# Identity transposes at the head left out, small operations and added zeros at new places, in an eight-core Mamba and feed-forward kernel

### What does this kernel compute?

```python
x = x + layernorm(mamba(layernorm(x)))        # x: (4, 1024, 256), 4 layers
x = x + layernorm(ffn(layernorm(x)))          # 256 -> 1024 (gated) -> 1024 -> 1024 -> 256

def mamba_mixer(x, ...):                      # E = 512 channels, 16 states
    xi, z = split(x @ ipw.T)
    u = silu(causal_conv4(xi) + cb)
    dt_in, Bm, C = split(u @ xpw.T)
    dt = softplus(dt_in @ dtw.T + dtb)
    def step(h, inp):
        h = exp(dt_t[..., None] * A) * h + (dt_t * u_t)[..., None] * B_t[:, None, :]
        return h, einsum('ben,bn->be', h, C_t)
    ...
    return ((y + u * Dp) * silu(z)) @ opw.T
```

### What does the change do?

The 78 transposes of the identity ahead of the first real work on TensorE are left out. In the four tables of places many small operations move by a quarter step to a few steps. `WARM_AT` gets 30 added zeros in each full stage where it had 6, and 44 in the last where it had 32. On GpSimd the root mean square of the last stage comes after step 2 instead of step 1 (`ROOT_BEHIND`). In the state-only stage, in which no sum is in progress, `add_zeros` issues nothing. No operation that computes anything is added or removed.

```diff
@@ -61,58 +61,58 @@
 
 
 TENSOR_AT = {
-    "full": {"norm": 4.5, "x0": 4.75, "x1": 5.25, "x2": 5.75, "x3": 6, "conv0": 7, "conv1": 7.25, "xdb": 9, "dt0": 9,
-             "dt1": 9, "dt2": 9, "dt3": 9, "z0": 11.75, "z1": 12.25, "dtT0": 13.75, "z2": 14, "z3": 17.5,
+    "full": {"norm": 4.5, "x0": 4.75, "x1": 5.25, "x2": 5.5, "x3": 6.25, "conv0": 7, "conv1": 7.75, "xdb": 9,
+             "dt0": 9, "dt1": 9, "dt2": 9, "dt3": 9, "z0": 12, "z1": 12.25, "dtT0": 13.5, "z2": 14, "z3": 17.5,
              "dtT1": 19.5, "dtT2": 22.5, "dtT3": 26.25},
-    "states": {"norm": 3, "x0": 3.5, "x1": 4.75, "x2": 5.25, "x3": 5.5, "conv0": 6.5, "conv1": 6.75, "xdb": 8.5,
-               "dt0": 9, "dt1": 9, "dt2": 9, "dt3": 9, "dtT0": 11.25, "dtT1": 15, "dtT2": 20.25, "dtT3": 25.25},
-    "last": {"norm": 5.75, "x0": 6.5, "x1": 6.5, "x2": 7.25, "x3": 8, "conv0": 8.25, "conv1": 8.75, "xdb": 10.5,
-             "dt0": 10.5, "dt1": 10.75, "dt2": 10.75, "dt3": 10.75, "z0": 11.75, "z1": 12.25, "z2": 12.75, "dtT0": 14,
-             "low": 15.75, "dtT1": 16.25, "z3": 17.75, "dtT2": 21, "dtT3": 24.75},
-    "first": {"z0": 16, "z1": 16.5, "dtT1": 17.5, "z2": 17.5, "z3": 19, "dtT2": 21.25, "dtT3": 27},
-    "output": {"back0": 9.75, "back1": 11.5, "back2": 14.75, "sum": 16.25, "back3": 16.75, "out0": 17.25,
-               "out1": 17.75},
-    "output_last": {"back0": 5.75, "back1": 8.75, "back2": 13, "part1": 13.75, "part0": 14},
-    "output_states": {"back0": 10.25, "back1": 12.25, "back2": 14.75, "sum": 16.5, "back3": 16.75, "out0": 17,
+    "states": {"norm": 3, "x0": 4, "x1": 4.75, "x2": 5.25, "x3": 5.5, "conv0": 6.5, "conv1": 6.75, "xdb": 8.5,
+               "dt0": 9, "dt1": 9, "dt2": 9, "dt3": 9, "dtT0": 11.25, "dtT1": 14.25, "dtT2": 20.25, "dtT3": 25.5},
+    "last": {"norm": 5.75, "x0": 6.5, "x1": 6.5, "x2": 7.25, "x3": 8, "conv0": 8.25, "conv1": 9.25, "xdb": 10.5,
+             "dt0": 10.5, "dt1": 10.75, "dt2": 10.75, "dt3": 10.75, "z0": 11.25, "z1": 12.25, "z2": 13.5,
+             "dtT0": 13.75, "low": 15.25, "z3": 17.75, "dtT1": 18, "dtT2": 21.5, "dtT3": 24.75},
+    "first": {"z0": 16, "z1": 17, "dtT1": 17.5, "z2": 17.5, "z3": 18.75, "dtT2": 20.25, "dtT3": 26.5},
+    "output": {"back0": 9.25, "back1": 11.75, "back2": 15, "sum": 16.25, "back3": 17, "out0": 17.25, "out1": 17.75},
+    "output_last": {"back0": 5.75, "back1": 8.75, "back2": 13, "part0": 13.75, "part1": 14.5},
+    "output_states": {"back0": 9.25, "back1": 13.5, "back2": 15.5, "sum": 16.75, "back3": 16.75, "out0": 17,
                       "out1": 18}}
 SCALAR_AT = {
-    "full": {"squares": 2.25, "normalise": 2.5, "hnT": 4.75, "x0": 4.75, "x1": 5.75, "x2": 6.5, "x3": 6.5,
-             "conv0": 7.5, "conv1": 8.75, "silu": 8.75, "xdb": 9.25, "dt0": 9.75, "dt1": 9.75, "dt2": 9.75,
-             "dt3": 9.75, "exp0": 9.75, "exp1": 9.75, "ln0": 11.25, "ln1": 12, "skip0": 12, "skip1": 12, "skip2": 12,
-             "skip3": 12, "z0": 12.25, "z1": 13.5, "dtT0": 13.75, "z2": 17, "z3": 18.75, "dtT1": 19.5, "dtT2": 23,
+    "full": {"squares": 2.25, "normalise": 2.5, "hnT": 4.75, "x0": 4.75, "x1": 5.75, "x2": 6.25, "x3": 6.5,
+             "conv0": 7.5, "conv1": 8.25, "silu": 8.75, "xdb": 9.25, "dt0": 9.75, "dt1": 9.75, "dt2": 9.75,
+             "dt3": 9.75, "exp0": 9.75, "exp1": 9.75, "ln0": 11.5, "ln1": 12, "skip0": 12, "skip1": 12, "skip2": 12,
+             "skip3": 12, "z0": 12.25, "z1": 13.5, "dtT0": 13.75, "z2": 16, "z3": 18.75, "dtT1": 19.5, "dtT2": 23,
              "dtT3": 26.75},
-    "states": {"squares": 2.25, "normalise": 2.75, "hnT": 2.75, "x0": 5.5, "x1": 5.75, "x2": 6.5, "x3": 6.5,
-               "conv0": 6.75, "conv1": 7.75, "silu": 8.5, "xdb": 9.5, "dt0": 9.75, "dt1": 9.75, "dt2": 9.75,
-               "dt3": 9.75, "exp0": 9.75, "exp1": 10, "ln0": 11, "ln1": 11, "skip0": 12, "skip1": 12, "skip2": 12,
-               "skip3": 13, "dtT0": 14.25, "dtT1": 15, "dtT2": 20.25, "dtT3": 27.25},
-    "last": {"low0": 2, "squares": 2.5, "low1": 2.5, "low2": 4.25, "low3": 4.25, "normalise": 4.5, "low4": 6,
-             "hnT": 6, "low5": 6.5, "x0": 7.25, "x1": 7.25, "x2": 7.75, "low6": 7.75, "x3": 8.25, "conv0": 9,
-             "low7": 9, "conv1": 10, "silu": 10.25, "low8": 10.25, "low9": 10.75, "low10": 11, "xdb": 11.5,
+    "states": {"squares": 2.75, "normalise": 2.75, "hnT": 2.75, "x0": 5, "x1": 5, "x2": 6.5, "x3": 6.5, "conv0": 6.75,
+               "conv1": 7.75, "silu": 8.5, "xdb": 8.75, "dt0": 9.75, "dt1": 9.75, "dt2": 9.75, "dt3": 9.75,
+               "exp0": 9.75, "exp1": 10, "ln0": 11, "ln1": 11, "skip0": 12, "skip1": 12, "skip2": 12.75,
+               "skip3": 12.75, "dtT0": 13.5, "dtT1": 14.25, "dtT2": 20.75, "dtT3": 27.25},
+    "last": {"low0": 2.25, "squares": 2.5, "low1": 2.5, "low2": 4.25, "low3": 4.25, "normalise": 5.25, "low4": 6,
+             "hnT": 6.25, "low5": 6.5, "x0": 7.25, "x1": 7.25, "x2": 7.75, "low6": 7.75, "x3": 8.25, "conv0": 9,
+             "low7": 9, "conv1": 10, "silu": 10.25, "low8": 10.75, "low9": 10.75, "low10": 11, "xdb": 11.5,
              "dt0": 12.25, "dt1": 12.25, "dt2": 12.25, "dt3": 12.25, "exp0": 12.25, "exp1": 12.25, "ln0": 12.25,
-             "ln1": 12.5, "z0": 13.25, "skip0": 13.5, "z1": 13.75, "dtT0": 15.25, "skip1": 15.5, "skip2": 15.5,
-             "skip3": 15.5, "z2": 16.25, "z3": 17.5, "dtT1": 18, "dtT2": 22.25, "dtT3": 26.25},
-    "first": {"z0": 16.25, "z1": 16.5, "ln1": 16.75, "skip1": 17.25, "skip2": 18, "z2": 18.25, "dtT1": 19,
-              "skip3": 19, "z3": 20.5, "dtT2": 21.5, "dtT3": 26.5},
-    "output": {"silu_z": 1, "y0": 5.25, "y1": 11.75, "y2": 15.5, "y3": 16.25},
-    "output_last": {"silu_z": 2, "y0": 4.75, "y1": 9.25, "y2": 12.25},
-    "output_states": {"y0": 5, "y1": 11, "y2": 14.25, "y3": 17.25}}
+             "ln1": 13.25, "z0": 13.25, "z1": 13.75, "skip0": 14.5, "dtT0": 14.75, "skip1": 15, "skip2": 15.5,
+             "skip3": 15.5, "z2": 16.25, "z3": 17.5, "dtT1": 18, "dtT2": 22.75, "dtT3": 26.75},
+    "first": {"z0": 16, "z1": 16, "ln1": 16.75, "skip1": 17.25, "z2": 17.75, "skip2": 18, "dtT1": 19, "skip3": 19.75,
+              "z3": 20.5, "dtT2": 20.5, "dtT3": 26.25},
+    "output": {"silu_z": 1.75, "y0": 8, "y1": 11.25, "y2": 15.5, "y3": 17},
+    "output_last": {"silu_z": 4.25, "y0": 4.75, "y1": 9.25, "y2": 12.25},
+    "output_states": {"y0": 4, "y1": 12.5, "y2": 14, "y3": 16.75}}
 VECTOR_AT = {
-    "full": {"convolve": 6.75, "rest0": 10.25, "rest1": 10.5, "sum0": 11.5, "sum1": 12.5, "dtu0": 12.5, "dtu1": 12.5,
+    "full": {"convolve": 7, "rest0": 10.25, "rest1": 10.5, "sum0": 11.5, "sum1": 12.5, "dtu0": 12.5, "dtu1": 12.5,
              "dtu2": 12.5, "dtu3": 12.5},
-    "states": {"convolve": 7, "rest0": 10.5, "rest1": 10.5, "sum0": 12.5, "sum1": 12.5, "dtu0": 12.5, "dtu1": 12.5,
+    "states": {"convolve": 6.75, "rest0": 10.5, "rest1": 10.5, "sum0": 12.5, "sum1": 12.5, "dtu0": 12.5, "dtu1": 12.5,
                "dtu2": 12.5, "dtu3": 12.5},
     "last": {"convolve": 8.25, "rest0": 12.5, "sum0": 13, "rest1": 13.25, "sum1": 13.25, "dtu0": 13.25, "dtu1": 13.25,
-             "dtu2": 15.5, "exact": 15.5, "dtu3": 15.75},
+             "dtu2": 15.5, "exact": 15.5, "dtu3": 16},
     "first": {"diagonals": 1.5, "rest1": 16.5, "sum1": 17, "dtu1": 17, "dtu2": 17, "dtu3": 17.5},
-    "output": {"gate0": 12, "gate1": 12.5, "gate2": 15.5, "gate3": 17, "residual0": 17.5, "residual1": 18.5},
-    "output_last": {"gate0": 5.75, "gate1": 9.5, "gate2": 13.75},
-    "output_states": {"gate0": 11.5, "gate1": 13.25, "gate2": 15.5, "gate3": 18, "residual0": 18.5, "residual1": 18.5}}
+    "output": {"gate0": 12, "gate1": 12.5, "gate2": 15.5, "gate3": 17, "residual0": 17.75, "residual1": 18.5},
+    "output_last": {"gate0": 6, "gate1": 10.5, "gate2": 13.75},
+    "output_states": {"gate0": 11.25, "gate1": 13.25, "gate2": 15.5, "gate3": 17.5, "residual0": 17.75,
+                      "residual1": 19}}
 
 WARM_AT = {
-    "full": {13.25: 6},
-    "last": {0.25: 4, 1: 2, 2.25: 3, 6.25: 8, 7: 2, 9.5: 6, 12: 4, 15.5: 3}}
-
-ROOT_BEHIND = {"full": 2, "states": 2, "last": 1}
+    "full": {3.5: 6, 4: 6, 12.5: 6, 12.75: 6, 14: 6},
+    "last": {0: 2, 0.75: 8, 2.25: 3, 4.75: 4, 9.25: 6, 9.5: 6, 11.5: 8, 11.75: 3, 12.5: 4}}
+
+ROOT_BEHIND = {"full": 2, "states": 2, "last": 2}
 
 
 
@@ -824,7 +824,6 @@
                     around(u, k + 0.75)
 
             pe.wait_ge(consts_made, 2)
-            keep_warm(78)
             norm_transposes(0)
             in_projection_x(0, range(EC))
             for n in range(len(PE_CONV_FIRST)):
```

### What does the profiler show before the change?

The page is one execution under the profiler, slowest core; times in us unless marked ns, Lnnn a source line. Parts: engine busy times, 40 slices in busy tenths (PEclk is TensorE's granted clock), DMA queues, the critical chain, the costliest instruction groups (busy, mean ns, idle before and its releaser), DMA issues. The chain is left out here.

```text
span 1150.4 us, 15230 instructions; the slowest of 8 cores (1130.3 to 1150.4 us)
## 1 busy us (share of the span) xinstructions
PE 992.0 (86%) x5678; PEld 785.1 (68%) x5678; DVE 933.2 (81%) x967; ACT 682.1 (59%) x1092; POOL 577.7 (50%) x184
## 2 busy tenths in 40 slices
PE   9889988987899888987899888995779778889997
PEld 5576667765786667756786577754765367779886
DVE  4699599996999799988999699978946299996414
ACT  5655754757554855666555755675489966431532
POOL 2166347744665466663666366663663037682000
PEclk9678779997999989998999889987887677899999
DMA  5800156104520176004600346003464291087000
GB/s 171 222 1 1 5 121 177 37 1 68 164 65 1 22 146 183 9 3 75 203 17 1 32 137 189 1 3 74 125 212 140 22 238 56 4 227 202 1 1 20
DMA packets 54603, 97.03 MB, mean 84 GB/s; under 512 B 34112, under 2 KB 40512, under 8 KB 46976
## 3 DMA queue, kind: packets, MB, share of 16 engines
q1 hardware_dynamic: 50864, 84.49, 29.4%
q0 software_dynamic: 3664, 11.53, 3.4%
HBM read 92.87 MB, written 3.26 MB: 84 GB/s over the span
## 5 line engine op out<-in xcount | busy, mean ns | idle before, releaser
L1376 POOL TENSOR_TENSOR hx<-dtu,b_all 128x2048 f32<-128x2048 f32 x63 | 286.7, 4552 | 382.3 <-DVE hx L1284 174.5
L733 PEld LDWEIGHTS bank<-diag_b,dtuT 128*128 128x128 f32 x2048 | 278.0, 216 | 79.6 <-issue 66.9
L733 PE MATMUL bank<-diag_b,dtuT 128*128 128x128 f32 x2048 | 289.3, 303 | 47.1 <-DVE hx L1252 42.6
L709 PE MATMUL bank<-ident,hx 128*128 128x128 f32 x1792 | 246.4, 298 | 30.3 <-DVE hx L1284 23.4
L1390 POOL TENSOR_TENSOR hx<-hx,c_all 128x2048 f32<-128x2048 f32 x57 | 259.2, 4547 | 22.6 <-DVE hx L1256 18.5
L709 PEld LDWEIGHTS bank<-ident,hx 128*128 128x128 f32 x1792 | 227.8, 155 | 53.2 <-DVE hx L1284 26.6
L1035 ACT ACTIVATE bank<-dt,aneg 128x512 f32<-128x512 f32 x224 | 151.9, 688 | 185.1 <-DVE hx L1256 184.8
L1252 DVE TENSOR_TENSOR_SCAN hx<-bank,hlast,hx 128x512 f32<-128x512 f32 x128 | 153.9, 1259 | 11.9 <-ACT bank L1035 11.9
L1256 DVE TENSOR_TENSOR_SCAN hx<-hx,hlast,bank 128x512 f32<-128x512 f32 x128 | 153.2, 1256 | 2.5 <-PE bank L733 2.5
L1035 ACT ACTIVATE hx<-dt,aneg 128x512 f32<-128x512 f32 x224 | 142.6, 709 | 0.0
L1284 DVE TENSOR_TENSOR hx<-hx,c_all 128x2048 f32<-128x2048 f32 x54 | 135.5, 2509 | 2.9
(11 more groups left out here) (145 smaller groups left out, 1212.9 us busy)
## 6 DMA issues: line engine op xcount, KB each, us to landing
c_all<-bc_rows SPq DMA_DIRECT2D x28, 1024.0 KB, 9.2
b_all<-bc_rows SPq DMA_DIRECT2D x16, 1024.0 KB, 12.7
diag_b<-diag_rows SPq DMA_DIRECT2D x14, 1024.0 KB, 8.5
c_all<-h_dram SPq DMA_DIRECT2D x8, 1024.0 KB, 7.0
h_True<-h_dram POOLq DMA_DIRECT2D x2, 4096.0 KB, 22.9
win<-w_in_dram SPq DMA_DIRECT2D x4, 1024.0 KB, 6.8
c_all<-w_dram SPq DMA_DIRECT2D x3, 1024.0 KB, 10.4
w_True<-w_dram POOLq DMA_DIRECT2D x3, 1024.0 KB, 12.8
```

The source lines that it names most:

```text
L709: i = pe.matmul(ysum[c % 2][:, t * P:(t + 1) * P], buffer(u, k)[:, n, t * P:(t + 1) * P], ident[:], is_transpose=True, start=False, stop=( ...
L733: i = pe.matmul(slot[n][:, t * P:(t + 1) * P], dtuT[:, t, c * P:(c + 1) * P], diag_b[:, (PE_GROUPS.index(g) * GROUP + n) * NT + t, :], sta ...
L1376: pool.tensor_tensor(buffer(u, k)[:], dtu[u % 2][:, c:c + 1, :].to_broadcast([P, GROUP, TOK]), b_all[POOL_GROUPS.index(g)][:], ALU.mult).t ...
```

### What were the times without the change?

| What | Before |
|---|---|
| median of 3 executions (range) | 1143.68 us (1143.07 to 1149.31) |
| profiled execution: time / span of the slowest core | 1152.21 us / 1150.4 us |
| TensorE matmul, busy share of the span | 86% |
| VectorE | 81% |
| ScalarE | 59% |
| GpSimd | 50% |
| mean granted TensorE clock, slowest core | 0.882 |

### What was predicted before the run?

Inside the stages VectorE was taken to set the pace, with TensorE following closely. From 1143.7 us, +2 (head), +5 (zeros), -8 (clock) and -5 (places) gave 1137.7, say 1138 us; range 1122 to 1153 us.

### Did it help?

Run time went up by 1.2%.

| What | Before | After |
|---|---|---|
| median of 4 executions (range) | 1144.69 us (1143.07 to 1149.31) | 1164.89 us (1153.10 to 1208.71) |
| ratio to before, 95% interval | | 1.0116 (1.0072 to 1.0160) |
| profiled execution, time / span of its slowest core | 1152.21 / 1150.4 us | 1153.10 / 1151.3 us |
| the same kernel measured again, 10 executions | 1144.56 us (25 executions) | 1147.85 us |
| ratio then, 95% interval | | 1.0033 (1.0015 to 1.0052) |

The ratios leave disturbed executions out (two of the four of the changed kernel at first), which the medians hold; so the two do not match. The forecast was 1138 us, and 1122 to 1153 us as the range: the time came out on the other side and above the range. Measured again the loss is about a third of what it was first (0.33% against 1.16%), still a loss.

The account below looks back on a forecast made before the run.

Parts of the forecast that it names:

- the head: Start of TensorE's work: without the 78 transposes, first useful transposes and projections begin at low clock, estimated 2 us lost.
- added zeros in the way: Full stages and last stage: 156 more zeros, 17 us of TensorE time, mostly fitting its idle time; 5 us charged.
- a higher clock through them: Where TensorE pauses: added zeros should raise its clock by an estimated 0.02, or 8 us gained.
- better places: Evictions and transposes moved by a quarter to three steps: some waits shorten, chunk 2 sums start later; net 5 us gained.
- The hope that some came back: After the head: some of the 2 us may return if the clock, 0.81 from 20 us on, sags less.
- The 4 us for each hundredth: Comparison of cores before: clock 0.929 goes with 1130.3 us, 0.882 with 1150.4 us, about 4 us per hundredth of clock.
- The other side: Zeros gain no clock and delay injections VectorE awaits: about 1153 us; chance of slower by over 0.5% 0.23.

### Why was the prediction wrong?

The forecast was 1138 us, 0.5% faster: +2 us for the head, +5 us for added zeros in the way, -8 us for a higher clock through them, -5 us for better places. Measured was a ratio of 1.0116 (1.0072 to 1.0160), and 1.0033 (1.0015 to 1.0052) when the same kernel was timed again. The two gains, 13 us together, are the steps that failed: the clock did not rise, and the places came to about nothing.

**The main cause of the measured outcome** has two parts. The part that repeats, 0.33% or about 3.8 us, is mostly the head (2.6 us): without the 78 identity transposes TensorE begins its real work at half clock, the eight first transposes and the x projection take 11.95 us where they took 8.22 us, and VectorE's first scan ends at 46.0 us instead of 43.4 us. That is work on the only path there is. In all eight profiled executions the first scan, averaged over the cores, ended at 46.0 to 46.5 us where the transposes were left out and at 43.2 to 44.2 us where they stood. Leaving out nothing but them made the mean span of the eight cores 2.5 us longer (1140.7 us over eight executions, 1138.2 us over 20 before), and with them put back in the changed kernel the ratio fell to 1.0005 (0.9980 to 1.0030).

The larger part, 0.8% of the first measurement, did not come back in 10 further executions. It goes with spells, stretches of about 160 us in which a pair of cores runs at 0.81 of TensorE's clock. In the first profiled execution two cores were in one from 709 to 866 us and ended at 1151 and 1150 us, while four cores that had no spell averaged 1138.7 us. The other execution that the first ratio rests on took 1160.31 us; two of its cores, at a mean clock of 0.89, lasted 1158.4 and 1155.7 us and the other six, at 0.90 to 0.91, 1139 to 1143 us. The kernel before meets them too: its profiled execution took 1152.21 us with spells, against 1153.10 us after. Executions above 1160 us were three of four in the first measurement, but two of 10 when the changed kernel was timed again and five of 25 with the kernel before. The added zeros don't bring the spells: alone they gave 0.9970 (0.9936 to 1.0005), with no spell in the profiled execution. That the spells made up the whole 0.8% is what the cores' spans and clocks suggest. It isn't shown by clock records for the executions that weren't profiled, and what starts a spell at one time and not at another stays open.

**"They and the first projections would begin at the low clock ... an estimated 2 us"** (the loss at the head): right in mechanism, a little small. It measured 2.6 us at the first scan, and 3.5 us at the start of the convolution; where the 0.9 us between the two are covered wasn't followed. The hope that some came back through a clock less throttled at the start isn't borne out: the first stage took 134.7 us on cores without a spell against 133.7 us before.

**"They should raise the clock where TensorE pauses, an estimated 0.02, or 8 us gained"** (the added zeros): this step failed. The mean clock of the cores without a spell was 0.920 before, 0.921 after, and 0.921 with the zeros alone, so nothing of the 0.02 came. Time at half clock, which the zeros were meant to shorten, was 184.8 us a core before, 184.6 us in the repeated changed kernel and 180.6 us with the zeros alone. The price was misread as well. The 4 us for each hundredth came from two cores, 0.929 with 1130.3 us and 0.882 with 1150.4 us. The slower of the two had spent 254 us at 0.8125, in two spells, and at half clock 177 us, hardly more than the other's 164 us. By these figures 0.041 of the 0.047 between the two clocks is the spells', and only about 0.005 is half-clock time.

**"I charge 5 us"** for zeros in the way: also too much. With the zeros alone the cores of the profiled execution averaged 1134.4 us, 2.1 us less than the spell-free ones before, so no cost of them shows; that they sat in TensorE's waits fits, but no wait was measured for it. There were 152 more of them and not 156: in the last stage those placed before its first sum are not issued, since no sum is in progress (62 records before, 214 after). Net, the forecast gave the zeros 3 us gained, and the run with them alone gave 3.4 us (0.30%), with 1 inside the interval: a sum near the mark from two terms that were both off, which is luck.

**"I put the net at 5 us gained"** for the new places: failed. With the places alone the cores without a spell averaged 1136.4 us against 1136.5 us, in one profiled execution. The last stage is 4.9 us shorter, but 2.5 us of that return behind the last scan, where one half of the last output projection's first part (2.76 us) now stands between the last injection and the last sums; the state-only stage is 1.3 us longer. Moving work from ahead of a wait to behind it, with both on the path to the end, is a shift and no gain. Moving y0 (the first eviction by ScalarE for the output) from 5.25 to 8, the example given, was among the moves that left the five stages after the first at 640 us together, as before.

**The other side, zeros that gain no clock and stand in front of injections, "then 12 of the 17 us and the head are paid"**: the sign was right and the clock did gain nothing, but the cost wasn't there. No zeros were seen to be paid for. The range ended at 1153 us because it had no term for spells, though the spans of before, 1130 to 1150 us for one program, held them.

What stays open: head, zeros and places taken one by one come to about 1.9 us less than before (+1.6, -3.4 and -0.1), the whole to 3.8 us more, with intervals that reach 2 to 4 us to either side of each ratio. In the whole, the stage before the state-only one takes 130.6 to 131.0 us and the state-only one 109.6 to 109.9 us; with the places alone they take 129.3 and 108.6 us. A cost of 2 to 3 us of the zeros together with the new places is possible: the run of the changed kernel with the old zeros (1.0018, 0.9994 to 1.0043) does not settle it.

### What carries over to other kernels?

Before pricing a clock gain, split the mean granted clock into its time at half speed, which filling work is meant to shorten, and its time at 0.81, which comes and goes with one and the same kernel; two cores of one run are no experiment on the clock. Warming work ahead of the first real matmuls cost nothing here, since they started at 12.54 us with it and without it, and it bought 2.6 us; so leave it in unless it delays something. And when a piece of work is moved from ahead of the last wait to behind it, count both sides.

### What did the runs show of the hardware that was not expected?

A spell at 0.8125 of TensorE's clock strikes two cores at a time: cores 0 and 1 had it at 750 us (0.81) while core 2 of the same die stood at 1.00, and cores 2 and 3 got theirs 130 us after cores 0 and 1. In the profiled executions of the kernel before, of the changed one, and of the versions timed on the first chip, it lasted 156 to 163 us and began, on 16 of 20 occasions (each core counted), between 830 and 842 us. It cost a core of the changed kernel about 7 to 12 us: 1150.8 us for cores 0 and 1 and 1145.8 us for 2 and 3 against 1138.7 us. On the second chip, where the changed kernel ran with the transposes put back and with the old zeros, spells were 4 to 37 us long and on most cores came back about once a stage. The Trainium skill, page "TensorE: Matmul & The Clock Gate", section "Part 1: The HAM clock gate", describes a peak-current limiter that takes a whole die to 13/16 of the clock once three cores of it run dense matmuls. The figure 13/16 agrees with these records; the whole die does not, since the pairs went in at different times or not at all.
